# Down projection of a feed-forward layer as seven products for eight in three passes, its inputs in fp16

**Profiler page.** The page is one execution under the profiler, slowest core; times in us unless marked ns, Lnnn a source line. Parts: engine busy times, 40 slices in busy tenths (PEclk is TensorE's granted clock), DMA queues, the critical chain, the costliest instruction groups (busy, mean ns, idle before and its releaser), DMA issues.

```text
span 1661.3 us, 24031 instructions; the slowest of 8 cores (1652.8 to 1661.3 us)
## 1 busy us (share of the span) xinstructions
PE 1622.7 (98%) x7563; PEld 740.7 (45%) x7644; DVE 950.7 (57%) x1601; ACT 443.6 (27%) x629; POOL 302.1 (18%) x463
## 2 busy tenths in 40 slices
PE   6999999999899999999999999999999999999997
PEld 2444444443344444444444444444444444444443
DVE  1226666644787867777703330777778777344555
ACT  1026556402433233233211011323332332000022
POOL 6015555530100000010000000001000101011043
PEclk9999999999999999999999999999999999999999
DMA  9979899877996544544458766755445445897122
GB/s 141 167 133 139 140 151 165 172 131 146 186 210 149 102 77 88 91 88 91 100 103 178 161 119 151 138 91 88 90 77 102 77 91 98 182 213 128 25 91 112
DMA packets 162538, 206.97 MB, mean 125 GB/s; under 512 B 109680, under 2 KB 111856, under 8 KB 161392
## 3 DMA queue, kind: packets, MB, share of 16 engines
q0 software_dynamic: 41152, 136.33, 47.8%
q1 hardware_dynamic: 119536, 60.45, 16.5%
q10 hardware_dynamic: 1728, 8.65, 1.3%
HBM read 282.98 MB, written 25.17 MB: 185 GB/s over the span
## 4 chain that ended last, share of the span: by engine, by line
PE 92%; DMA 5%; POOL 1%; DVE 1%; issue 1%; ACT 0%; DVEq 0%; ACTq 0%; POOLq 0%; SPq 0%
PE ps L395 46%; PE ps L465 22%; PE ps L354 6%; PE ps L492 5%; PE ps L307 3%; DMA wk<-wk_os 3%; PE ps L290 2%; DMA wo<-wo_bs 2%; PE ps L371 2%; PE ps L330 1%; PE ps L332 1%; PE ps L265 1%; PE ps L337 1%; PE ps L277 1%; PE ps L268 1%
## 5 line engine op out<-in xcount | busy, mean ns | idle before, releaser
L465 PE MATMUL ps<-wd,ht 128*128 128x512 bf16 x1630 | 357.4, 379 | 2.7 <-DVE wd L555 0.9
L465 PEld LDWEIGHTS ps<-wd,ht 128*128 128x128 bf16 x1664 | 162.6, 98 | 197.4 <-issue 1.5
L395 PE MATMUL ps<-yT,cmb 128*128 128x512 f16 x1024 | 228.6, 382 | 4.2 <-DVE yT L677 4.2
L395 PE MATMUL ps<-yA,raw 128*128 128x512 f16 x1024 | 226.2, 379 | 0.0
L395 PE MATMUL ps<-yC,cmb 128*128 128x512 f16 x1024 | 226.2, 379 | 0.0
L1119 POOL DMA_DIRECT2D raw<-wg_is x64 | 34.0, 531 | 697.6 <-PE ps L395 599.1
L395 PEld LDWEIGHTS ps<-yT,cmb 128*128 128x128 f16 x1024 | 100.6, 98 | 127.0 <-issue 7.7
L395 PEld LDWEIGHTS ps<-yC,cmb 128*128 128x128 f16 x1024 | 100.2, 98 | 120.8
L395 PEld LDWEIGHTS ps<-yA,raw 128*128 128x128 f16 x1024 | 100.2, 98 | 120.8
L612 DVE TENSOR_REDUCE mins<-ps 128x1 f32<-128x640 f32 x128 | 105.2, 822 | 79.9 <-PE ps L337 79.9
L976 ACT ACTIVATE raw<-raw 128x2048 f16<-128x2048 f16 x64 | 121.7, 1904 | 52.3 <-DMA raw<-wg_is 51.0
(11 more groups left out here) (118 smaller groups left out, 1738.0 us busy)
## 6 DMA issues: line engine op xcount, KB each, us to landing
raw<-wg_is POOLq DMA_DIRECT2D x64, 512.0 KB, 5.0
raw<-wu_is POOLq DMA_DIRECT2D x64, 512.0 KB, 7.3
wd<-wd_bs POOLq DMA_DIRECT2D x52, 512.0 KB, 6.8
wq<-wq_os POOLq DMA_DIRECT2D x16, 512.0 KB, 36.6
wo<-wo_bs POOLq DMA_DIRECT2D x16, 512.0 KB, 7.6
Sx<-x_res POOLq DMA_DIRECT2D x32, 256.0 KB, 6.8
ybk<-y1s SPq DMA_DIRECT2D x32, 256.0 KB, 8.8
y1s<-ybk SPq DMA_DIRECT2D x32, 256.0 KB, 6.4
```

Source lines behind the costliest of these rows:

```text
L395: mm = t.matmul(bank((14 * p + x) % 8), w[:, 128 * k:128 * k + 128], y[:, 512 * k:512 * k + 512], start=(k == 0), stop=(k == 7))
L465: mm = t.matmul(bank(j), hcols((4 * s + c) % HALF, 128 * j, 128), wd[w % 4][:, 512 * c:512 * c + 512], start=(n == 0 and c == 0), stop=(n ...
```

**Timings so far.**

| | before |
|---|---|
| time, median of 3 runs | 1660.06 us (1660.05 to 1661.18) |
| span of the profiled execution (slowest core) | 1661.3 us |
| TensorE matmul busy | 1622.7 us (98%) |
| VectorE busy | 950.7 us (57%) |
| ScalarE busy | 443.6 us (27%) |
| GpSimd busy | 302.1 us (18%) |
| chain that ended last | TensorE 92%, DMA 5%, GpSimd 1%, VectorE 1% |

**Computes.**

```python
def _dequant(wq, scale):
    return (wq.astype(jnp.float32) - 128.0) * scale[:, None]

# x: (2, 4096, 2048) after attention; gate_w, up_w: (8192, 2048); down_w: (2048, 8192), int32 in 0..255
g = jnp.einsum('bsh,ih->bsi', x, _dequant(gate_w, gate_scale))
u = jnp.einsum('bsh,ih->bsi', x, _dequant(up_w, up_scale))
h = jax.nn.silu(g) * u
y = jnp.einsum('bsi,hi->bsh', h, _dequant(down_w, down_scale))
x = _layernorm(x + y)
```

**Modification.** The down projection becomes six passes: three parts of the inner dimension (12, 10 and 10 of the 32 pairs) by two halves of the output columns. The four quarters of h and of the weights in a pass are combined by seven or eight sums over fp16 tiles on VectorE, in place; seven products of 4 token tiles each go to PSUM; ScalarE copies the first to SBUF, and VectorE adds the others up, forms 16 output tiles per pass and scales each. In the first two passes a DMA adds each output tile to the residual in DRAM; in the last four GpSimd adds it to the residual in SBUF. The parts of h are stored to DRAM and read again, since the sums overwrite them. The inner dimension's third part is computed before the second one and waits in DRAM. h is multiplied by a common factor so that it fits fp16, and the column scales by its inverse. The order of the last pass is different: its products m7 and m4 come last, by turns, and the final statistics and norms are placed between their evacuations.

```diff
 BIG = 1.0e30
-HALF = 32
 NP = IC // 2
-HP = NP // 2
-FIN = 12
+NA, NC, NB = 12, 10, 10
+ND = 6
+KF = 2.0 ** -23
 NIT = HQ * NQT
...
     y1s = nc.dram_tensor("y1s", [NQT, 128, D], F32)
+    hs = nc.dram_tensor("hs", [3, 2, 128, 6144], F16)
+    hc0 = nc.dram_tensor("hc0", [4, 128, 2048], F16)
...
+            def dfree(i, name, j):
+                if name in ("m1", "m2") and i in (0, 2):
+                    y = (6 if name == "m1" else 10) + j
+                    reader = (ac_a, ve_b, ve_u2, ve_u3, ve_c21, ve_c22, ve_c12)[y // 2]
+                    t.wait_ge(reader, 2 * ((NA if i == 0 else NP) - 1) + y % 2 + 1)
+                elif name == "m1":
+                    t.wait_ge(ve_ev, evd(i - 1, "m5", j))
+                elif name == "m2":
+                    t.wait_ge(ve_ev, evd(i - 1, "m4", j))
+                else:
+                    prev = dorder(i)[dorder(i).index(name) - 2]
+                    if prev == "m1":
+                        t.wait_ge(ac_u, 4 * i + j + 1)
+                    else:
+                        t.wait_ge(ve_ev, evd(i, prev, j))
...
+            def dready(i, name):
+                s = i // 2
...
+                elif name == "m6":
+                    t.wait_ge(ve_sum, sumd(i, "hs2", 2))
+                    t.wait_ge(ve_sum, sumd(i, "wt2", 2))
+                elif name == "m3":
+                    t.wait_ge(ve_sum, sumd(i, "hs4", 2))
+                    t.wait_ge(ac_wc, 3 * i + 3)
+                elif name == "m7":
+                    t.wait_ge(ve_sum, sumd(i, "hs3", 2))
+                    t.wait_ge(ve_sum, sumd(i, "wt3", 2))
+                elif name == "m5":
+                    t.wait_ge(ve_sum, sumd(2 * s, "hs1", 2))
+                    t.wait_ge(ve_sum, sumd(i, "wt1", 2))
+                else:
+                    t.wait_ge(ve_sum, sumd(i, "wt4", 2))
+                    if s < 2:
+                        t.wait_ge(ve_h, 4 * (NA, NP)[s])
+                    else:
+                        t.wait_ge(ld_hc[1], 32)
...
+            def dtile(i, name, j):
+                s, n = i // 2, sum(dsizes(i))
+                q = dict(m1=0, m2=1, m6=0, m3=1, m7=0, m5=2, m4=3)[name]
+                w = wslot(i, role(i)[dict(m1=0, m2=1, m6=0, m3=3, m7=2, m5=3, m4=1)[name]])
+                dfree(i, name, j)
+                for k in range(n):
+                    wk_ = w[:, 512 * k:512 * k + 512]
+                    if i == ND - 1 and name == "m5":
+                        wk_ = tn[k // 4][:, 512 * (k % 4):512 * (k % 4) + 512]
+                    mm = t.matmul(dbank(i, name, j), H[s][q][k // 4][:, 512 * (k % 4) + 128 * j:512 * (k % 4) + 128 * j + 128],
+                                  wk_, start=(k == 0), stop=(k == n - 1))
+                mm.then_inc(pe_d, 1)
...
+            def hs2(i):
+                s = i // 2
+                v.wait_ge(pe_d, pd(i, "m1", 3))
+                v.wait_ge(ve_sum, sumd(2 * s, "hs1", 2))
+                if i % 2 == 0:
+                    v.wait_ge(st_h, (96, 256, 160)[s])
+                for g in range(3):
+                    v.tensor_tensor(H[s][0][g][:, :], H[s][2][g][:, :], H[s][0][g][:, :],
+                                    ALU.subtract).then_inc(ve_sum, 1)
...
+            def wt3(i):
+                _, _, b12, b22 = role(i)
+                v.wait_ge(ld_w[b12], 48 * (i + 1))
+                v.wait_ge(ld_w[b22], 48 * (i + 1))
+                for g in range(3):
+                    v.tensor_tensor(wgrp(i, b12, g), wgrp(i, b22, g), wgrp(i, b12, g),
+                                    ALU.subtract).then_inc(ve_sum, 1)
+            def wt2(i):
+                b11, _, b12, _ = role(i)
+                v.wait_ge(pe_d, pd(i, "m1", 3))
+                for g in range(3):
+                    v.wait_ge(ve_sum, sumd(i, "wt3", g))
+                    v.tensor_tensor(wgrp(i, b11, g), wgrp(i, b12, g), wgrp(i, b11, g), ALU.add).then_inc(ve_sum, 1)
...
+            def out_slot(i, e):
+                n = 16 * i + e
+                if n == 0:
+                    v.wait_ge(st_sp[3], 64)
+                if 8 <= n < 32:
+                    v.wait_ge(st_t[n % 8], 16 * (n // 8))
+                if n >= 36:
+                    v.wait_ge(po_ac, n - 35)
+                return tring(n)[:, :]
...
+            def e2(i, j):
+                v.wait_ge(pe_d, pd(i, "m2", j))
+                v.wait_ge(ac_u, 4 * i + j + 1)
+                v.tensor_tensor(out_slot(i, j), U[j][:, :], dbank(i, "m2", j), ALU.add).then_inc(ve_ev, 1)
...
+            def e5(i, j):
+                v.wait_ge(pe_d, pd(i, "m5", j))
+                v.wait_ge(ve_ev, evd(i, "m3", j))
+                v.tensor_tensor(out_slot(i, 4 + 2 * j), V[j][:, :], dbank(i, "m5", j), ALU.add).then_inc(ve_ev, 1)
+                v.wait_ge(ve_ev, evd(i, "m7", j))
+                v.tensor_tensor(out_slot(i, 5 + 2 * j), U[j][:, :], dbank(i, "m5", j), ALU.add).then_inc(ve_ev, 1)
+            def e4(i, j):
+                v.wait_ge(pe_d, pd(i, "m4", j))
+                v.tensor_tensor(out_slot(i, 12 + j), U[j][:, :], dbank(i, "m4", j), ALU.subtract).then_inc(ve_ev, 1)
...
+            def scale(i, e, n):
+                _, b = dout(i, e)
+                t_ = tring(16 * i + e)[:, :]
+                v.wait_ge(ve_ev, n)
+                v.tensor_tensor(t_, t_, dsc[:, 512 * b:512 * b + 512], ALU.mult).then_inc(ve_sc, 1)
...
+            def down(i):
+                if i % 2 == 0:
+                    hs1(i // 2)
+                wt3(i)
+                hs2(i)
+                wt2(i)
+                for j in range(4):
+                    e2(i, j)
+                    if j > 0:
+                        scale(i, j - 1, evd(i, "m2", j - 1))
+                hs4(i)
+                scale(i, 3, evd(i, "m2", 3))
+                for j in range(3):
+                    e6(i, j)
+                hs3(i)
+                e6(i, 3)
+                wt4(i)
+                for j in range(3):
+                    e3(i, j)
+                wt1(i)
+                e3(i, 3)
+                for j in range(4):
+                    e7(i, j)
...
+                    e4(i, j)
+                    if j > 0:
+                        scale(i, 11 + j, evd(i, "m4", j - 1))
+                scale(i, 15, evd(i, "m4", 3))
+                if i == 1:
...
+            v.tensor_scalar(dsc[:, :], dsc[:, :], dm[:, :], None, ALU.mult).then_inc(ve_al, 1)
+            v.wait_ge(ve_al, 8)
+            down(0)
+            down(1)
+            for p in range(NA, NP):
+                hpair(p)
...
+            wt3(I)
+            hs2(I)
...
+            for j in range(NQT):
+                stats(j, 0)
...
+            for j in range(4):
+                v.wait_ge(pe_d, pd(I, "m7", j))
+                v.wait_ge(ve_ev, evd(I, "m5", j))
+                v.tensor_tensor(out_slot(I, 8 + 2 * j), V[j][:, :], dbank(I, "m7", j), ALU.add).then_inc(ve_ev, 1)
+                v.tensor_tensor(U[j][:, :], U[j][:, :], dbank(I, "m7", j), ALU.add).then_inc(ve_ev, 1)
+                scale(I, 8 + 2 * j, evd(I, "m7", j) - 1)
+                if j == 0:
+                    stats(3, 3)
+                    norm(3)
+                else:
+                    stats(j + 3, 3)
+                    stats(j + 3, 2)
+                    norm(j + 3)
+                v.wait_ge(pe_d, pd(I, "m4", j))
+                v.wait_ge(ve_ev, evd(I, "m7", j))
+                v.tensor_tensor(out_slot(I, 9 + 2 * j), U[j][:, :], dbank(I, "m4", j), ALU.subtract).then_inc(ve_ev, 1)
+                scale(I, 9 + 2 * j, evd(I, "m4", j))
             last = Sy[NQT - 1]
...
+            def cen_w(i, r):
+                slot = role(i)[r]
+                s.wait_ge(ld_w[slot], 48 * (i + 1))
+                if r == 3:
+                    s.wait_ge(ve_sum, sumd(i, "wt3", 2))
+                w = wslot(i, slot)[:, :]
+                s.activation(w, w, AF.Copy, bias=-128.0, scale=1.0).then_inc(ac_wc, 1)
             cen1(0, 0)
             cen1(0, 1)
...
+            def wl(i, r, k):
+                slot = role(i)[r]
+                if i < 2:
+                    src = wd_f[12 * i + 3 * r + k, :, :]
+                elif k < 2:
+                    src = wd_f[24 + 8 * (i - 2) + 2 * r + k, :, :]
+                else:
+                    src = wd_h[4 * (i - 2) + r, :, :]
+                g.dma_start(wgrp(i, slot, k), src).then_inc(ld_w[slot], 16)
+            def wlq(i, r):
+                for k in range(3):
+                    wl(i, r, k)
+            def acc(i, e):
+                n = 16 * i + e
+                j, b = dout(i, e)
+                g.wait_ge(ve_sc, n + 1)
+                if n == 0:
+                    for x, c in enumerate((16, 16, 32, 64)):
+                        g.wait_ge(st_sp[x], c)
+                g.dma_start(y1s[j, :, 512 * b:512 * b + 512], tring(n)[:, :],
+                            accum_op=ALU.add).then_inc(st_t[n % 8], 16)
+            def padd(i, e):
+                n = 16 * i + e
+                j, b = dout(i, e)
```

(159 more changed lines are left out.)

600 lines of the change are left out of this document (343 added, 257 removed).

**Estimate beforehand.** The prediction took TensorE to set the pace in the down projection: 1660 us less 55 for saved matmuls, plus 17 for third-product waits and 20 at the end, gave 1642 us, between 1622 and 1660.

**Outcome.** The edit cost 5.0% of the run time.

The changed kernel takes 1746.1 us (median of five runs), 1.0502 times the time before (95% interval 1.0481 to 1.0523): 5% slower.

The account below looks back on a forecast made before the run.

Parts of the forecast that it names:

- what is saved and what one instruction costs: Down projection: 256 fewer matmuls at 0.216 us take 55 us off the path; one fp16 sum takes about 3 us.
- the end: Last down pass: statistics and norms add about 30 us on VectorE, so the kernel ends some 20 us later.
- the wait for the third product: Five down passes: late last weights and three sums delay the third product 3 to 5 us each, 17 in all.
- the sum: Whole kernel: 1660 - 55 + 17 + 20 = 1642 us, from matmuls saved, third-product waits and the later end.
- should follow TensorE: Middle of a down pass: VectorE needs some 52 us of a 60 us pass, so it keeps up with TensorE.
- The stated way to the other side: Six down passes: weights, h parts and adding DMAs collide, 12 us more wait each, about 1700 us; chance of slower 0.08.

Follow-up runs that it names:

- all suspects out: Changed kernel with plain stores in two passes, short last weights, constant maximum, unnormed residual, short and earlier GpSimd additions, 20 statistics fewer: 1662.1 us, 0.9996 of the time before.

**Why the prediction was wrong.**

**The prediction was 1642 us, faster; the kernel takes 1746 us, slower by 5%.** The main cause: six passes of 1792 matmuls, 387 us at the pace of before, took 454 us (172.6 and 281.4 us), because TensorE waited in them for VectorE, which was itself late through GpSimd's additions, through output buffers not yet free and through late weights. These 67 us are more than the 55 us that the seven products save. Another 61 us were lost outside the passes: 18 at the start, 17 in the first gate and up pairs, 6 in the second block and 20 at the end. With the suspected DMA work and GpSimd and VectorE work left out together, the six passes took 404 us and the kernel 1662 us, the time before. The stores and reloads of h were never taken out, so what they cost is not shown.

**Right: what is saved and what one instruction costs.** The prediction said that 256 matmuls at 0.216 us, 55 us, go from the path. The same pace holds after: 80 matmuls without a wait before them took 17.43 us, 0.218 us each. A sum over fp16 weights was put at 3 us and took 2.95 us for 5120 columns.

**Right in size, in part by luck: the end.** It was put at 20 us more, because the last pass also carries statistics and norms on VectorE. Measured, the time after the last matmul went from 9.2 to 29.1 us, and TensorE waited 6 us for VectorE before its last 70 matmuls. (The 12 us read for the end before left out 24 short matmuls behind the last row of the chain.) But with 20 of the 32 statistics and the other suspects left out the end still took 26.1 us, so most of it is not those statistics: it is the last evacuations and norms, 6 us on VectorE for each token tile, one after another. Over core 0's last 58 us (columns: stretch, its length, busy us of TensorE, its weight loads, VectorE, ScalarE and GpSimd, granted clock, DMA share, GB/s) VectorE was busy for 45.7 us and TensorE for 24.2 us:

```profile
1660.00:1718.00 58.00, 24.22 (x99) 9.98 (x96) 45.69 (x89) 21.07 (x24) 13.95 (x11) 0.74 0.37 145
```

**Wrong: the wait for the third product, 17 us in the sum.** It was put at 3 to 5 us on each of five passes, because the last quarter of the weights is issued late, lands 11 us later, and three sums stand behind it. The six passes lost 67 us: about 0, 26, 4, 8, 11 and 16 us. The mechanism holds in two places. In the third pass, on the slowest core, VectorE waited 7.7 us for late weights and TensorE 2.8 us for the sums, as forecast. Between the first and the second pass the last load landed 40 us after its issue, in line with other loads and behind adding DMAs that take 21 us each at the median. With that load cut to 128 columns the two passes took 163.3 us instead of 172.6 us; with plain stores instead of adding ones, 165.2 us; with both, and the other suspects out, 155.3 us, so 10 us stay unexplained. In the last three passes, on the same core, the load landed 8 to 10 us after its issue, within the estimate, and VectorE waited at most 1.5 us for it: cut short there, it gave 2 of the last four passes' 281 us, no clear gain.

**Wrong: VectorE "should follow TensorE" inside a pass.** The estimate was 52 us of work in 60 us, from durations of VectorE alone. Beside GpSimd's additions a scaling takes 1.2 us instead of 0.64 us, and VectorE stands 4.9 us a pass for one of four output buffers that GpSimd frees late. So it enters each of the last three passes behind time, and its three sums start late however early the weights land. With GpSimd's additions cut to 32 columns the last four passes took 272.9 us instead of 281.4 us, and then the weights came last. With the short load, the short and earlier additions and 20 statistics less, all in one kernel, they took 248.6 us, 33 us less, while the load alone gave 2, the short additions 8 and the earlier ones 4. The waits hide each other, and the fourth pass shows it: it took 68 to 69 us in the changed kernel and with each of these edits alone, and 60 us, its pace without a wait, with all of them. There VectorE waited 1.5 us for weights in the changed kernel, and 6.5 or 7 us once the additions were short or early. In the last pass, where 15 of the 33 us lie, the statistics were left out only together with the rest; how much is theirs was not settled.

**Left out: the clock.** TensorE kept 2.4 GHz throughout the down projection before (granted clock 1.00 in both halves), and no price was set on restarts. After a wait of 5 us, 80 matmuls took 20.1 us instead of 17.4 us. Of the 39 us lost in the last four passes on the slowest core, the gaps are 28 us; the other 11 us are what the matmuls behind the gaps took longer, part of them at 1.2 GHz.

**Left out: the edits outside the down projection.** The sum had no term for them. Sending the maximum of the scales through DRAM to all partitions cost 19 us at the start, and by the trace it is the store of 128 single numbers, not the broadcast behind it, that keeps the first loads back (20 GB/s instead of 166 GB/s before the broadcast is issued): with a constant instead, gate and up began at 422.7 us and not at 441.4 us (424.6 us in the kernel with all suspects out). Eight stores of 1 MB, six of them in one burst in front of the third pair's weights, cost 11 us: with these six spread out, the first 12 pairs took 302.6 us and not 314.0 us. Taking GpSimd's norming of the same data away changed nothing there (314.1 us). The adding DMAs also cost the 6 us in the second gate and up block (10 to 12 us on four of the cores), which went with plain stores.

**The stated way to the other side** was that weights, parts of h and adding DMAs get in each other's way and each of six passes waits 12 us more than the forecast, with about 1700 us; 72 us on top of 1642 us are 1714 us. Measured, the passes lost 50 us more than forecast, 8 us a pass on average. Its cause was shown only between the first two passes, and it too lacked the start and the first pairs.

**What to carry to other kernels.**

An algorithm that saves matmuls moves the work to the engines that feed TensorE, so add up VectorE's time in each pass with the durations it has beside GpSimd, and follow each in-order queue to see what stands behind what. Price every edit of a large change, also the small ones far from its centre: here a maximum sent through DRAM and the place of six stores cost more than half of what the matmuls gave. When taking out one suspect gives little, take all of them out together before calling them innocent.

**What the runs showed of the hardware.**

- A DMA that adds 256 KB to DRAM landed after 21 us at the median, a plain store in the same place after 10.4 us. The first four, ahead of the loads for the second pass, landed after 4.4 to 6.6 us and after 2.6 to 2.7 us.
- While a DMA that stores 128 numbers of 4 bytes from 128 partitions to DRAM was in flight (13 to 20 us to land; every core had one), the other loads of core 4 moved 20 GB/s at a busy share of 1.28, against 166 GB/s at 1.11 in the same 10 us without it.
- VectorE's fp16 sums stretch beside GpSimd as its fp32 ones do: three of them took 5.09 us instead of 2.95 us, and 3.07 us where GpSimd added only 32 columns.
